# Expert weights and activations as pairs of 16-bit floats in a fused transformer kernel

**Trace summary.** One profiled execution on the slowest core, in us unless ns is written; L12 is line 12 of the kernel. 1 busy time (PEld: TensorE's weight loads), 2 busy tenths in 40 slices (PEclk: granted clock), 3 DMA queues, 4 the chain that ended last, 5 costly groups with the idle time before them and its releaser, 6 DMA issues.

```text
span 413.8 us, 14357 instructions
## 1 busy us (share of the span) xinstructions
PE 388.5 (94%) x5999; PEld 322.5 (78%) x5999; DVE 303.8 (73%) x693; ACT 267.0 (65%) x553; POOL 208.3 (50%) x257
## 2 busy tenths in 40 slices
PE   6889989999999999889999999999889989999996
PEld 4567766777677777669999897778778878989995
DVE  7787989998688888758999996787997768222220
ACT  3588878887888888986454533823999136444441
POOL 2566677666566665106644440610498634445530
PEclk9999999999999999999999999999999999999999
DMA  5637731642321110380000017120000590000000
GB/s 162 230 117 245 232 123 52 195 141 73 85 65 39 30 29 6 114 320 2 2 2 1 2 44 306 39 103 2 2 0 3 176 388 2 2 1 2 0 2 25
DMA packets 10832, 34.78 MB, mean 84 GB/s; under 512 B 2192, under 2 KB 7312, under 8 KB 8976
## 3 DMA queue, kind: packets, MB, share of 16 engines
q1 hardware_dynamic: 10624, 33.86, 23.9%
q10 hardware_dynamic: 144, 0.00, 0.0%
HBM read 33.60 MB, written 0.26 MB: 82 GB/s over the span
## 4 chain that ended last, share of the span: by engine, by line
PE 59%; DVE 18%; POOL 9%; issue 8%; ACT 3%; DMA 1%; SPq 0%; DVEq 0%; POOLq 0%; ACTq 0%
PE ps L1833 10%; PE ps L1790 8%; PE ps L1244 8%; PE ps L1226 6%; PE ps L1820 4%; PE ps L1803 3%; PE ps L956 3%; PE ps L938 3%; PE ps L454 2%; PE ps L897 2%; POOL sb_halves L1632 2%; ACT sb_arena L1741 2%; PE ps L904 2%; DVE sb_big L635 2%; PE ps L1214 1%
## 5 line engine op out<-in xcount | busy, mean ns | idle before, releaser
L1741 ACT ACTIVATE sb_arena<-ps 128x1024 f32<-128x1024 f32 x128 | 123.8, 1020 | 19.2 <-PE ps L1820 18.3
L1833 PE MATMUL ps<-sb_arena 128*25 128x128 f32 (+1 forms) x2048 | 69.7, 274 | 1.9 <-issue 1.3
L1833 PEld LDWEIGHTS ps<-sb_arena 128*25 128x25 f32 (+1 forms) x2048 | 50.4, 97 | 10.0 <-issue 1.8
L1790 PE MATMUL ps<-sb_halves 128*128 128x512 f32 x192 | 53.0, 411 | 3.4 <-POOL sb_halves L1632 2.5
L1282 POOL TENSOR_TENSOR sb_halves<-sb_big,sb_halves 128x704 fp32r<-128x704 f32 x19 | 32.1, 1689 | 38.4 <-ACT sb_halves L1274 38.4
L1790 PEld LDWEIGHTS ps<-sb_halves 128*128 128x128 f32 x192 | 33.5, 188 | 16.0 <-issue 6.0
L1392 DVE SCALAR_TENSOR_TENSOR sb_arena<-ps,sb_w_q,sb_arena 128x176 f32<-128x176 f32 x40 | 15.9, 401 | 40.3 <-ACT sb_arena L1300 40.0
L1244 PE MATMUL ps<-sb_halves 128*128 128x352 f32 x240 | 43.7, 333 | 1.8 <-DVE sb_halves L1345 1.0
L544 POOL TENSOR_TENSOR sb_halves<-sb_big,sb_halves 128x256 fp32r<-128x256 f32 x28 | 21.6, 793 | 44.3 <-ACT sb_halves L528 44.3
L1623 POOL TENSOR_TENSOR sb_big<-sb_arena 128x256 f32<-128x256 f32 x30 | 18.7, 624 | 47.0 <-DVE sb_arena L1500 47.0
L1244 PEld LDWEIGHTS ps<-sb_halves 128*128 128x128 f32 x240 | 39.0, 189 | 3.6 <-issue 2.4
(11 more groups left out here) (249 smaller groups left out, 850.6 us busy)
## 6 DMA issues: line engine op xcount, KB each, us to landing
sb_arena<-in_ctx SPq DMA_DIRECT2D x32, 128.0 KB, 2.8
sb_mid<-in_w_down SPq DMA_DIRECT2D x1, 3584.0 KB, 11.7
sb_big<-in_w_gu SPq DMA_DIRECT2D x1, 3520.0 KB, 11.8
sb_mid<-in_w_ffn SPq DMA_DIRECT2D x3, 768.0 KB, 4.5
sb_big<-in_w_gu SPq DMA_DIRECT2D x1, 2112.0 KB, 8.0
sb_big<-in_w_q SPq DMA_DIRECT2D x2, 1024.0 KB, 5.1
sb_big<-in_w_k SPq DMA_DIRECT2D x2, 1024.0 KB, 6.3
sb_big<-in_w_v SPq DMA_DIRECT2D x2, 1024.0 KB, 5.7
```

Source lines behind the costliest of these rows:

```text
L1741: nc.scalar.activation(probs[:, n % P_SLOTS].rearrange("p a g n -> p a (g n)"), ps[:, bank:bank + 2], ACT.Exp, scale=XD ** -0.5).then_inc( ...
L1790: i = T.matmul(ps[:, 7], ctx_half[:, t % 2, c, kt], wkv_half[:, d, kt], start=(n + kt == 0), stop=(n == 2 and kt == KT - 1))
L1833: i = T.matmul(ps[32 * gg:32 * gg + m, 6, j * P:(j + 1) * P], v_sb[:, t % V_SLOTS, 4 * gg + j, head], probs[:, n % P_SLOTS, a, gg], start= ...
```

**Old kernel.**

| what | value |
|---|---|
| time, three runs | 415.88, 417.14, 417.5 us; median 417.14 us |
| profiled execution, span from first to last instruction | 413.8 us |
| granted TensorE clock, mean over the span | 1.000 |
| busy: PE, PEld | 388.5 us (94%), 322.5 us (78%) |
| busy: DVE, ACT, POOL | 303.8, 267.0, 208.3 us |
| PE gate/up matmuls (L1244) | 240 records, 43.7 us busy |
| PE down matmuls (L1226) | 112 records, 26.9 us busy |
| expert stage, first gate/up matmul to the last addition | about 337.4 to 411 us |

**Reference program.**

```python
def _L1_ffn_ref(hidden_states, gate_w, expert_gate_up, expert_down, shared_gate_up, shared_down, shared_gate_vec):
    E, K, I, SI = (16, 4, 176, 704)
    def _silu_mul(gu, inter):
        return jax.nn.silu(gu[:, :inter]) * gu[:, inter:]
    x = hidden_states.reshape(-1, H)                      # 256 rows, H = 256
    routing_probs = jax.nn.softmax(x @ gate_w.T, axis=-1)
    topk_w, topk_idx = jax.lax.top_k(routing_probs, K)
    topk_w = topk_w / topk_w.sum(axis=-1, keepdims=True)
    combine = (jax.nn.one_hot(topk_idx, E, dtype=x.dtype) * topk_w[..., None]).sum(1)
    shared = _silu_mul(x @ shared_gate_up.T, SI) @ shared_down.T
    shared = shared * jax.nn.sigmoid(x @ shared_gate_vec.T)
    def step(acc, ew):
        w_gu, w_d, cw = ew
        h = _silu_mul(x @ w_gu.T, I)
        return (acc + h @ w_d.T * cw[:, None], None)
    ...
    return (shared + sparse).reshape(orig_shape)
```

**Modification.** The split parts become 16-bit floats, and all weights are multiplied by 256 first; the factor is taken out again in Silu's scale, in the routing weights and in the last addition. Gate/up weights get three slots in place of two. For the first three units GpSimd scales the weights in place and makes the low parts; for the others ScalarE casts with the scale and VectorE makes the low part. GpSimd scales and splits the down weights, pair by pair, into free buffers. Turned units are copied as the high part by ScalarE, and VectorE subtracts that from PSUM to get the low part; the down product becomes three 16-bit products.

```diff
-        xe_half = halves[:, 0:1024].rearrange("p (c k n) -> p c k n", c=2, k=KT)
-        gu_half = halves[:, 1024:3840].rearrange("p (s c k n) -> p s c k n", s=2, c=2, k=KT)
+        pairs = theta[:].bitcast(F16)
+        xe_half = pairs[:, 0:1024].rearrange("p (c k n) -> p c k n", c=2, k=KT)
+        gu_half = [a.rearrange("p (c k n) -> p c k n", c=2, k=KT) for a in (
+            pairs[:, 1024:2432], pairs[:, 2432:3840], w_q4[:].rearrange("p k n -> p (k n)")[:, 512:1216].bitcast(F16))]
+        FIRST = 3
...
-        HT = cut(7040, 4 * 512).rearrange("p (s t b n) -> p s t b n", s=4, t=2, b=B)
+        HT = cut(7040, 4 * 512).bitcast(F16).rearrange("p (s c t b n) -> p s c t b n", s=4, c=2, t=2, b=B)
...
                 if n >= 2:
-                    pe.wait_ge(sem("HT_taken"), n - 1)
+                    pe.wait_ge(sem("HT_low"), n - 1)
...
             def down(n):
-                pe.wait_ge(sem("HT_taken"), n + 1)
+                pe.wait_ge(sem("HT_low"), n + 1)
+                pe.wait_ge(sem("down_low"), n + 1)
                 if n == 0:
-                    pe.wait_ge(sem("down_loaded"), 16)
                     pe.wait_ge(sem("logits_taken"), 1)
                 for b in range(B):
                     for u in range(2):
-                        t, w = PAIRS[n] + u, rows_of(PAIRS[n] + u)
-                        i = T.matmul(ps[:, b, 0:D], HT[0:w, n % 4, u, b], w_down[0:w, t], start=(n + u == 0),
-                                     stop=(n == DT // 2 - 1 and u == 1))
+                        w = rows_of(PAIRS[n] + u)
+                        for c, d in HALF_PRODUCTS:
+                            i = T.matmul(ps[:, b, 0:D], HT[0:w, n % 4, c, u, b], down_pair(n, d)[0:w, u * D:(u + 1) * D],
+                                         start=(n + u + c + d == 0), stop=(n == DT // 2 - 1 and u == d == 1))
...
         def unit_high(act, u):
 
-            if u >= 2:
-                act.wait_ge(sem("gu_projected"), B * (u - 1))
+            if u >= 3:
+                act.wait_ge(sem("gu_projected"), B * (u - 2))
+            else:
+                act.wait_ge(sem("gu_scaled"), u + 1)
...
-            nc.scalar.copy(gu_half[:, u % 2, 0], unit_weights(u)).then_inc(sem("gu_high"), 1)
+            nc.scalar.activation(gu_half[u % 3][:, 0], unit_weights(u), ACT.Copy, scale=1.0 if u < FIRST else W_SCALE
+                                 ).then_inc(sem("gu_high"), 1)
+
+        def pool_scaled_units(pool):
+
+            pool.wait_ge(sem("gu_loaded"), 16 * 3)
+            for u in range(FIRST):
+                nc.gpsimd.tensor_scalar(unit_weights(u), unit_weights(u), W_SCALE, 1.0, ALU.mult, ALU.mult
+                                        ).then_inc(sem("gu_scaled"), 1)
 
         def pool_experts(pool):
-
-            for u in range(UNITS):
-                if u == 2:
-                    continue
-                pool.wait_ge(sem("gu_high"), u + 1 - (u > 2))
-                nc.gpsimd.tensor_tensor(gu_half[:, u % 2, 1], unit_weights(u),
-                                        gu_half[:, u % 2, 0].bitcast(F32), ALU.subtract).then_inc(sem("gu_low"), 1)
+            G = nc.gpsimd
+            for u in range(FIRST):
+                pool.wait_ge(sem("gu_high"), u + 1)
+                G.tensor_tensor(gu_half[u % 3][:, 1], unit_weights(u), gu_half[u % 3][:, 0], ALU.subtract
+                                ).then_inc(sem("first_low"), 1)
+            pool.wait_ge(sem("down_loaded"), 16)
+            pool.wait_ge(sem("phase_out"), B)
+            for n in range(DT // 2):
+                t = PAIRS[n]
+                pair = w_down[:, t:t + 2].rearrange("p t n -> p (t n)")
+                G.tensor_scalar(pair, pair, W_SCALE, 1.0, ALU.mult, ALU.mult).then_inc(sem("down_scaled"), 1)
+                pool.wait_ge(sem("down_scaled"), n + 1)
+                G.tensor_copy(down_pair(n, 0), pair).then_inc(sem("down_high"), 1)
+                pool.wait_ge(sem("down_high"), n + 1)
+                G.tensor_tensor(down_pair(n, 1), pair, down_pair(n, 0), ALU.subtract).then_inc(sem("down_low"), 1)
...
-                    if 0 < u < UNITS - 2:
-                        unit_high(act, u + 2)
+                    if u + FIRST < UNITS:
+                        unit_high(act, u + FIRST)
...
+            high = HT[:, n % 4, 0].rearrange("p t b n -> p (t b n)")
             if PAIRS[n] + 2 < DT:
-                nc.scalar.copy(HT[:, n % 4].rearrange("p t b n -> p (t b n)"), ps[:, 6 + n % 2]).then_inc(sem("HT_taken"), 1)
+                nc.scalar.copy(high, ps[:, 6 + n % 2]).then_inc(sem("HT_high"), 1)
...
-            dve.wait_ge(sem("gu_loaded"), 16 * 3)
-            dve.wait_ge(sem("gu_projected"), B)
-            V.tensor_copy(gu_half[:, 0, 0], unit_weights(2)).then_inc(sem("third_high"), 1)
-            dve.wait_ge(sem("third_high"), 1)
-            V.tensor_tensor(gu_half[:, 0, 1], unit_weights(2), gu_half[:, 0, 0].bitcast(F32), ALU.subtract
-                            ).then_inc(sem("third_low"), 1)
...
+            def unit_low(u):
+
+                dve.wait_ge(sem("gu_high"), u + 1)
+                V.scalar_tensor_tensor(gu_half[u % 3][:, 1], unit_weights(u), W_SCALE, gu_half[u % 3][:, 0], ALU.mult,
+                                       ALU.subtract).then_inc(sem("gu_low"), 1)
+
+            def low_H(n):
+
+                dve.wait_ge(sem("HT_high"), n + 1)
...
+                for u in range(2):
+                    w = rows_of(PAIRS[n] + u)
+                    i = V.tensor_tensor(HT[0:w, n % 4, 1, u].rearrange("p b n -> p (b n)"),
+                                        ps[0:w, 6 + n % 2, u * 256:u * 256 + 256],
+                                        HT[0:w, n % 4, 0, u].rearrange("p b n -> p (b n)"), ALU.subtract)
+                i.then_inc(sem("HT_low"), 1)
...
+                if b == 0:
+                    while low < DT // 2 and units_of(low) <= k // B - 2:
+                        low_H(low)
+                        low += 1
+                if b == 0 and 1 <= k // B <= UNITS - FIRST:
+                    unit_low(k // B + FIRST - 1)
```

More of the change, by code:

```diff
@@ L52 @@
 TURN_AT = 13
+W_SCALE = 256.0
 LATE_GU = slice(4 * 2 * EI, E * 2 * EI)
@@ L293, in build_program, with down_pair @@
         yT = cut(0, 6 * 256).rearrange("p (t n) -> p t n", t=6)
-        xe_half = halves[:, 0:1024].rearrange("p (c k n) -> p c k n", c=2, k=KT)
-        gu_half = halves[:, 1024:3840].rearrange("p (s c k n) -> p s c k n", s=2, c=2, k=KT)
+        pairs = theta[:].bitcast(F16)
[3 more added lines that the diff above has]
+        FIRST = 3
+        down_homes = ((w_ri[:].rearrange("p c t n -> p (c t n)").bitcast(F16),
+                       w_conv[:].rearrange("p w n -> p (w n)").bitcast(F16)),
+                      (mid[:, DT * D:DT * D + 1536].bitcast(F16), w_x[:].bitcast(F16),
+                       w_mem[:].rearrange("p k n -> p (k n)").bitcast(F16)))
+        def down_pair(n, c):
+            t = PAIRS[n]
+            for home, tiles in zip(down_homes[c], ((24, 4), (12, 12, 4))[c]):
+                if t < tiles:
+                    return home[:, t * D:(t + 2) * D]
+                t -= tiles
         H = cut(0, B * UNITS * EI).rearrange("p (b n) -> p b n", b=B)
-        HT = cut(7040, 4 * 512).rearrange("p (s t b n) -> p s t b n", s=4, t=2, b=B)
+        HT = cut(7040, 4 * 512).bitcast(F16).rearrange("p (s c t b n) -> p s c t b n", s=4, c=2, t=2, b=B)
         esg = cut(9088, 4 * EI).rearrange("p (s n) -> p s n", s=4)
@@ L1233, in tensor_experts @@
                     pe.wait_ge(sem("h_ready"), k - 3)
-                if b == 0 and u == 2:
-                    pe.wait_ge(sem("third_low"), 1)
+                if b == 0 and u < FIRST:
+                    pe.wait_ge(sem("first_low"), u + 1)
                 elif b == 0:
-                    pe.wait_ge(sem("gu_low"), u + 1 - (u > 2))
+                    pe.wait_ge(sem("gu_low"), u + 1 - FIRST)
                 for n, (d, c) in enumerate(HALF_PRODUCTS):
@@ L1243, in tensor_experts @@
                     for kt in range(KT):
-                        i = T.matmul(ps[:, 2 + k % 4, 0:2 * EI], xe_half[:, c, kt, b * P:b * P + P], gu_half[:, u % 2, d, kt],
+                        i = T.matmul(ps[:, 2 + k % 4, 0:2 * EI], xe_half[:, c, kt, b * P:b * P + P], gu_half[u % 3][:, d, kt],
                                      start=(n + kt == 0), stop=(n == 2 and kt == KT - 1))
@@ new lines, in pool_scaled_units @@
+        def pool_scaled_units(pool):
[3 more added lines that the diff above has]
+                                        ).then_inc(sem("gu_scaled"), 1)
+        def pool_experts(pool):
+            G = nc.gpsimd
[6 more added lines that the diff above has]
+            for n in range(DT // 2):
+                t = PAIRS[n]
+                pair = w_down[:, t:t + 2].rearrange("p t n -> p (t n)")
[4 more added lines that the diff above has]
+                G.tensor_tensor(down_pair(n, 1), pair, down_pair(n, 0), ALU.subtract).then_inc(sem("down_low"), 1)
@@ L1285, in scalar_experts @@
```

(42 more changed lines are left out.)

**Forecast.** The prediction took TensorE to bound the expert stage and summed 5.3 (down) + 2 (gate/up) + 0.5 (VectorE's split) - 1.8 (waiting) = 6.0 us, from 417.1 to 411.1 us, range 407.5 to 415.0.

**Outcome.** Faster: a run takes 0.93% less time than it did.

The changed kernel takes 412.32 us (median of 8 runs, 411.33 to 415.26) against 417.12 us (8 runs, 415.60 to 419.57), 4.8 us less by the medians. The ratio of the runs is 0.9907, with a 95% interval of 0.9885 to 0.9928, which is 3.9 us (3.0 to 4.8): the kernel is faster. Its profiled execution took 411.95 us and spans 410.4 us.

A forecast was written before the change was run, and what follows sets the result against it.

The forecast's parts named there:

- TensorE bounds the stage, and the number of gate/up matmuls stays: Expert stage: from 337 us TensorE's matmuls follow each other almost to the end; gate/up keeps its count in 16 bits.
- Twelve 16-bit down products take 1.35 us in place of 1.73, 5.3 us in all: Expert stage, down products of a pair: 12 matmuls of 256 columns at 112 ns; 14 pairs save 5.3 us.
- Gate/up products some 9 ns less each, 2 us: Expert stage, gate/up matmuls: 153 ns in place of 162 on about 220 of them, saving 2 us.
- VectorE's split of the third unit goes, two others come between the routing steps, and 0.5 us remains as a gain: VectorE around the routing: 0.54 and 0.89 us leave the chain, two later splits come in, 0.5 us is saved.
- Turned units pass two more subtractions: 0.2 us, 7 times, and 0.4 us at the tail, 1.8 us back: Before down products: ScalarE (0.59 us), then two VectorE subtractions (0.42 us each) make TensorE wait, costing 1.8 us.
- GpSimd's split takes 3.4 us a pair and does not bind: GpSimd's down-weight split: 3.4 us a pair, pair 14 ready near 390 us, ahead of TensorE's need near 400.

**Why the prediction came out as it did.**

The measured cause of the outcome: the matmuls of the expert stage became cheaper by 8.9 us in 16-bit floats, 3.0 us at gate/up (162 to 149 ns, 240 times) and 5.9 us at the down products (1.73 to 1.31 us a pair, 14 times), and 4.5 us of that were given back in waiting for VectorE, which makes new low parts for the down products, so that the stage shrank from 73.2 to 68.8 us and the kernel from 417.1 to 412.3 us. In what follows, the opening of the stage is the stretch from its first gate/up product to its first down product. With the down products back in 32 bits and nothing split for them, the gate/up saving arrived whole (2.96 us in the stage; 2.0 us in the time, 1.1 to 3.0 by its interval); with three low parts of weights and GpSimd's split of the down weights (but for the first pair) cut to 2 columns, and VectorE's subtraction put ahead in its order, the stage came to 64.9 us, close to the 64.3 that TensorE's own saving would leave.

Point by point:

- *TensorE bounds the stage, and the number of gate/up matmuls stays.* Right for the stretch behind the opening: TensorE is busy for 25.4 of the 26 us from 354 to 380. It does not hold for the opening, where TensorE is busy for only 12.0 of 16 us (338 to 354). The reading that the matmuls follow each other on the chain from 337 us was wrong for the kernel before already: from 340.12 to 348.65 us its chain ran through VectorE.
- *Twelve 16-bit down products take 1.35 us in place of 1.73, 5.3 us in all.* They took 1.31, so 5.9 us. In plain 32-bit a product of 256 columns took 2 records of 216 ns, 432 ns, against 109 ns for one 16-bit product. The Trainium skill's "FP8 and Floating Point Precision", section "TensorE Precision Notes", says that true FP32 takes four passes; the trace agrees, with a factor of 3.96, and three 16-bit products are three of them.
- *Gate/up products some 9 ns less each, 2 us.* They became 12.5 ns shorter, 149 ns, on all 240: 3.0 us. Their weight loads halved, from 189 to 98 ns a record. The Trainium skill's "TensorE: Matmul & The Clock Gate", section "Weight-path perf modes — Fast Weight Load (FWL) and DoubleRow", has a faster load for inputs that are not FP32, about twice as fast on this chip; the load's records agree. That the shorter loads are what shortened the spacing was not tested apart.
- *VectorE's split of the third unit goes, two others come between the routing steps, and 0.5 us remains as a gain.* This step failed. The opening took 13.76 us in the kernel before and 15.67 in the changed one, a loss of 1.9 us. Against the kernel with the down products back in 32 bits, 13.08 us, it is 2.6 us. The first down product has to wait until VectorE has made the low part of the first turned units, and in VectorE's order that stands behind the routing steps, three low parts of units (0.80 to 0.84 us each) and H products: TensorE waited 1.8 us for it. The prediction counted the new splits against the one that went, but not the new instruction that had to queue behind them. It also put VectorE's stalls beside GpSimd at nothing: two routing steps took 1.28 and 1.22 us in the kernel before and 0.17 and 0.19 us once GpSimd had no work in the stage, and with the split of the down weights such stalls came back. Cutting the three low parts to 2 columns gave 1.0 us of the opening back in one trace, and cutting GpSimd's split also 1.0, but the opening of a kernel in which neither was cut came out 1.0 us longer (16.63 us), so what each is worth alone stays open.
- *Turned units pass two more subtractions: 0.2 us, 7 times, and 0.4 us at the tail, 1.8 us back.* Right in size behind the opening, though made up otherwise: with the subtraction put ahead of the next H product the rest of the stage went from 53.09 to 51.35 us, 1.7 us. TensorE waited six times there, 0.16 to 0.18 us each, and the down products behind a wait took 1.48 us in place of 1.31; the wait at the tail was 0.16 us. The seventh wait is that of the opening, 1.8 us and not 0.2.
- *GpSimd's split takes 3.4 us a pair and does not bind.* It took 3.1 us a pair, the last part was ready at 388.6 us, and TensorE never waited for it. What was left out is that it slows VectorE: a split of 704 columns took 0.88 us with GpSimd quiet and 1.08 in the mean of the 14 that VectorE made while GpSimd was splitting, and a routing step of 32 columns took 1.12 us in place of 0.18.

That the sum came out near the time (6.0 us expected, 4.8 measured by the medians, 3.9 by the ratio) is in part luck, because two errors stood against each other: TensorE's work shrank by 8.9 us instead of 7.3, and the opening gave 2.6 us of that back instead of adding 0.5. With 1.8 us for the other waits the stage's sum is 8.9 - 2.6 - 1.8 = 4.5 us; 73.19 to 68.76 is 4.4.

**What to carry to other kernels.**

When the instructions of the engine that bounds a stage become cheaper, count what feeds them in the order of the engine that now makes their inputs: a new step that is short by itself costs what stands ahead of it in that engine's queue, and most where that engine is already full (here the routing at the start of the stage, where the wait was 1.8 us against 0.16 to 0.18 later on). Cut such a stage at an instruction that both kernels have, and read each part for itself; here one part gained 6.3 us and the other lost 1.9. Count also which steps of the feeding engine meet an engine that stalls it, as their length changes with the partner's work (here 0.18 to 1.12 us for one step). Putting the new step ahead of the next step's work in the queue, with nothing left out, was worth another 1.7 us in the part where the queue was not full.

**What the runs showed of the hardware.**

VectorE instructions with two inputs in the on-chip memory run into GpSimd's. A split of 2 columns took 0.16 us where GpSimd's own instructions had 2 columns, and 1.09 us when it began 0.08 us behind a GpSimd subtraction of 512 columns, ending 0.01 us after it. The other way round, a GpSimd subtraction of 2 columns took 0.85 us in place of 0.20 when it began 0.08 us behind a VectorE split of 704 columns. That split took 0.88 us with GpSimd quiet and up to 1.70 us beside it; GpSimd's own scaling of 512 elements took 0.61 us at best and 1.27 at worst. The Trainium skill's "SBUF — State Buffer", section "Who interferes with whom", says that a VectorE instruction with two SBUF inputs contends with a GpSimd instruction that reads SBUF, and that the order of issue decides which of the two blocks; the trace agrees in these numbers, on both sides. A VectorE instruction with a single input was stalled too: in the kernel before, a cast of 16 columns took 1.28 us, ending 0.02 us after a GpSimd subtraction, and with the down products back in 32 bits 0.17 us, where GpSimd was quiet.
